# Pairing the residual adds on GpSimd and reordering three VectorE operations in a two-scan recurrent kernel

## The chip, the cores and the metric

One core of one Trainium2 chip. The metric is the device time of one execution in microseconds; the number given for a kernel is the median over its runs. The profile is that of one execution, taken by the hardware profiler.

## The reference, cut to what matters

Two recurrent layers, each with a residual connection, run over 32 time steps, 32 batch rows and 256 features, in float32. The first is a GRU, the second a FitzHugh-Nagumo oscillator that is advanced by one fourth-order Runge-Kutta step per time step and is driven by what the first layer gives.

```python
def cell(h, x):                       # GRU
    gi = x @ W_ih + b_ih;  gh = h @ W_hh + b_hh
    r = sigmoid(i_r + h_r);  z = sigmoid(i_z + h_z)
    n = tanh(i_n + r * h_n)
    h_new = (1 - z) * n + z * h

def _derivative(q, p, drive):         # oscillator
    dq = q - q**3 / 3 - p + drive + tanh(q) @ coupling.T + bias
    dp = EPSILON * (q + ALPHA - BETA * p)
# four derivatives per time step (Runge-Kutta), then q and p are clipped to [-20, 20]

x = x + GRU(initial=cond_2048, inputs=x)
x = x + oscillator(q0=cond_2048, p0=cond_2048, drive=x)   # the sequence of q
```

## The kernel before

Features lie on the 128 partitions. One time step of one layer is a tile of 128 x 64: two feature halves of 32 batch rows each. All engines' programs are written out by hand, instruction by instruction, and are held together by semaphores; there is no scheduler. Each engine runs its list strictly in order.

A loop body `body(i)`, i = 1 to 32, does two things at a time: the oscillator's step i - 1 in its four Runge-Kutta stages, s = 0 to 3, and the GRU's step i, whose pieces are threaded between the stages. A stage is a loop through four engines. `advance` (VectorE) makes the new point q from the coupling product in PSUM and the cubic term `cub`, and writes it to PSUM (`q1`, `q3` in the tile `ps_q_odd`, `q2` in `ps_q_even`, the last in SBUF as `qraw`). ScalarE takes its tanh into `t`. TensorE multiplies the high part of `t` with the coupling matrix (8 of 12 matmuls), while VectorE computes the low part `t2` (`tanh_rest`, line 579); TensorE then does the remaining 4 matmuls with `t2`, and VectorE can advance again.

What VectorE does between `tanh_rest` and the next `advance` is the cubic term (`cube`), the seed of the next product in PSUM, and pieces of the GRU and of the oscillator's second variable p:

- `recovery(r, ...)` adds stage r's share to p's sum. `recovery(0)` reads `hist_q` and `pacc_p` and writes `pacc_0`, all three in SBUF. `recovery(2)` reads `q2` from PSUM and `pacc_1` from SBUF.
- `candidate_point` (out: `npre`) reads `rh` in SBUF and `ps_i` in PSUM; ScalarE's `candidate` takes the tanh of it (`n`), and `new_share` (out: `nzb`) reads `z` and `n`, both in SBUF.
- `state` makes the new GRU state in `hist_h`; `add_drive` (out: `drive`) reads `hist_h` and `xbw`, both in SBUF. Its result goes into the seeds of the next step.

All of these but `tanh_rest` and `state` go through the helper `stt` at line 575 in the trace; they are told apart by tile names.

GpSimd (POOL) runs small tensor_tensor operations, all from SBUF to SBUF. Its list in a step begins each group with a wait for a `t2_ready`, so that its groups follow VectorE's `tanh_rest` of the stage. After `t2_ready[0]`: two adds `base_d` and one `base_q`; after `t2_ready[1]`: `kept_share` (out: `zh`) and the second `base_q`; after `t2_ready[2]`: `state_rest` (the low part of the GRU state, line 239, out: `h`), which TensorE needs in stage 2's tail, and then the residual add of the finished time step i - 2 into `outb` (line 261); after `t2_ready[3]`: in odd steps the GRU's residual add of two time steps (line 271, 128 x 128), in even ones the low part of a piece of x (line 275).

SyncE stores `outb` to HBM in pairs of time steps (line 187), when both of a pair have been added, and the last two time steps one by one. The last time step's add is VectorE's (line 745).

Of the kernel before, what the change touches and what calls it, by code (L numbers as in the profile page):

```python
# [46 lines left out]
def build(nc, x_in, cond_in, wih_in, whh_in, biases_in, coup_in, fbias_in, out):  # L47
    f32 = mybir.dt.float32
    f16 = mybir.dt.float16
    ALU = mybir.AluOpType  # L50
# [6 lines left out]
    with ctx:  # L57
# [82 lines left out]
        def at(t, width=W):  # L140
            return bass.ds(t * width, width)
# [27 lines left out]
        @block.sync  # L169
        def _(sp):  # L170

            sp.dma_start(cond[:, :], cond_in).then_inc(ld_state, 16)
            sp.dma_start(x[:, 0 : XFIRST * W], x_in[:, 0:XFIRST, :].rearrange("p t w -> p (t w)")).then_inc(ld_x0, 16)

            sp.wait_ge(brow_zero, 1)
            sp.dma_start(brow[0:P:32, :], biases_in).then_inc(ld_b, 16)
            sp.dma_start(wih[:, 0, :], wih_in[:, 0, :]).then_inc(ld_wih[0], 16)
            sp.dma_start(fbias[:, :], fbias_in).then_inc(ld_fb, 16)
            sp.dma_start(wih[:, 1, :], wih_in[:, 1, :]).then_inc(ld_wih[1], 16)
            for k in range(2):  # L180
                sp.dma_start(whh[:, k, :], whh_in[:, k, :]).then_inc(ld_whh[k], 16)
            sp.dma_start(coup[:, :, :], coup_in).then_inc(ld_coup, 16)
            sp.dma_start(x[:, XFIRST * W :], x_in[:, XFIRST:, :].rearrange("p t w -> p (t w)")).then_inc(ld_x, 16)

            for c in range(T // 2 - 1):
                sp.wait_ge(out_ready, 2 * c + 2)
                sp.dma_start(out[2 * c : 2 * c + 2, :, :].rearrange("o p w -> p o w"),
                             two(outb, c).rearrange("p (o w) -> p o w", o=2)).then_inc(stored, 16)
            for k in range(2):
                t_out = T - 2 + k  # L190
                sp.wait_ge(out_ready, t_out + 1)
                sp.dma_start(out[t_out : t_out + 1, :, :].rearrange("o p w -> p (o w)"), outb[:, at(t_out)]).then_inc(stored, 16)
            sp.wait_ge(stored, 16 * (T // 2 + 1))

        @block.gpsimd
        def _(pool):
            pool.memset(pick_both[:, :], 1.0).then_inc(picks, 1)
            pool.memset(brow[:, :], 0.0).then_inc(brow_zero, 1)
            pool.memset(pick_ih[:, :], 0.0).then_inc(picks0, 1)
            pool.memset(pick_hh[:, :], 0.0).then_inc(picks0, 1)  # L200
            pool.wait_ge(picks0, 2)
            for r in (0, 64):
                pool.memset(pick_ih[r : r + 32, :], 1.0).then_inc(picks, 1)
                pool.memset(pick_hh[r + 32 : r + 64, :], 1.0).then_inc(picks, 1)

            pool.wait_ge(ld_b, 16)
            pool.wait_ge(picks, 5)
            pool.tensor_scalar(brow_s[64:128, :], brow[64:128, :], WSCALE, None, ALU.mult).then_inc(brow_scaled, 1)
            pool.wait_ge(brow_scaled, 1)
            pool.wait_ge(hi_b, 1)  # L210
            pool.tensor_tensor(bsp[64:128, :], brow_s[64:128, :], bsp[64:128, :], ALU.subtract).then_inc(lo_b, 1)

            pool.wait_ge(ld_coup, 16)
            pool.wait_ge(lo_b, 1)
            pool.tensor_scalar(coup_s[:, :], coup[:, 1, :], WSCALE, None, ALU.mult).then_inc(coup_scaled, 1)
            pool.wait_ge(coup_scaled, 1)
            pool.wait_ge(hi_coup, 1)
            pool.tensor_tensor(cp2[:, 1, :], coup_s[:, :], cp1[:, 1, :], ALU.subtract).then_inc(lo_coup, 1)

            pool.wait_ge(g0_h1, 1)  # L220
            pool.tensor_tensor(h2[:, :], h_of(0), h1[:, :], ALU.subtract).then_inc(g0_h2, 1)

            def base_with_drive(s, i):
                pool.wait_ge(sp0_ready[s], i)
                pool.wait_ge(drive_ready, i)
                pool.tensor_tensor(base_d[s][:, :], sp0[s][:, :], drive[:, :], ALU.add).then_inc(base_d_ready[s], 1)  # L226

            def base_with_q0(s, i):
                pool.wait_ge(base_d_ready[s], i)
                pool.wait_ge(sq0_ready[s], i)  # L230
                pool.tensor_tensor(base_q[s][:, :], sq0[s][:, :], base_d[s][:, :], ALU.add).then_inc(base_q_ready[s], 1)  # L231

            def kept_share(i):
                pool.wait_ge(z_ready, i)
                pool.tensor_tensor(zh[:, :], z[:, :], h_of(i - 1), ALU.mult).then_inc(zh_ready, 1)

            def state_rest(i):
                pool.wait_ge(h1_ready, i)
                pool.tensor_tensor(h2[:, :], h_of(i), h1[:, :], ALU.subtract).then_inc(h2_ready, 1)  # L239

            def body(i, last_gru=False, last=False):
                first = i == 1

                pool.wait_ge(t2_ready[0], i)
                base_with_drive(2, i)
                base_with_drive(3, i)
                base_with_q0(2, i)

                pool.wait_ge(t2_ready[1], i)
                if not (first or last):  # L250
                    kept_share(i)
                base_with_q0(3, i)

                pool.wait_ge(t2_ready[2], i)
                if first:
                    kept_share(i)
                elif not (last_gru or last):
                    state_rest(i)
                if not first:
                    pool.wait_ge(y_ready, i // 2)  # L260
                    pool.tensor_tensor(outb[:, at(i - 2)], outb[:, at(i - 2)], hist_q[:, at(i - 2)], ALU.add).then_inc(out_ready, 1)
                if last:
                    return

                pool.wait_ge(t2_ready[3], i)
                if first:
                    state_rest(i)
                if i % 2 == 1:
                    c = (i - 1) // 2
                    pool.wait_ge(h_ready, i)  # L270
                    pool.tensor_tensor(two(outb, c), two(x, c), two(hist_h, c), ALU.add).then_inc(y_ready, 1)
                elif i // 2 + 1 < T // 2:
                    c = i // 2 + 1
                    pool.wait_ge(xhi_ready, i // 2)
                    pool.tensor_tensor(x_pair(c, 1), two(x, c).rearrange("p (t w) -> p t w", t=2), x_pair(c, 0),
                                       ALU.subtract).then_inc(xlo_ready, 1)

            steps(body)
# [294 lines left out]
        def _(dve):  # L573
# [68 lines left out]
            def candidate_point(i):  # L642
                dve.wait_ge(m_ready, i)
                stt(npre[:, :], rh[:, :], 0.5, ps_i[:, 0:W]).then_inc(npre_ready, 1)

            def new_share(i):

                dve.wait_ge(n_ready, i)
                dve.wait_ge(z_ready, i)
                stt(nzb[:, :], z[:, :], 1.0, n[:, :], ALU.subtract, ALU.mult).then_inc(nzb_ready, 1)  # L650
# [11 lines left out]
            def recovery(r, i, point, before, before_ready, dst, dst_ready):  # L662
                dve.wait_ge(before_ready, i)
                stt(dst, point, P_OF_Q[r], before, ALU.mult, ALU.add).then_inc(dst_ready, 1)

            def body(i, last_gru=False, last=False):
# [20 lines left out]
                advance(0, i, q1, q_ready[1])  # L687


                if not last:  # L690
                    recovery(0, i, q0(i), pacc_p[:, :], pacc_p_ready, pacc[0][:, :], pacc_ready[0])
                if not (first or last):
                    candidate_point(i)
                tanh_rest(1, i)
                cube(1, i, sq[:, :], q1)
                dve.wait_ge(base_q_ready[2], i)
# [15 lines left out]
                dve.wait_ge(base_q_ready[3], i)  # L712
                stt(base31[:, :], q1, BASE_OF_Q[3][1], base_q[3][:, :]).then_inc(base31_ready, 1)
                cube(2, i, sq[:, :], q2)
                if not last:
                    recovery(2, i, q2, pacc[1][:, :], pacc_ready[1], pacc[2][:, :], pacc_ready[2])
                advance(2, i, q3, q_ready[3])


# [1 line left out]
                stt(ps_other[:, 0:W], q2, BASE_OF_Q[3][2], base31[:, :]).then_inc(seed_ready[3], 1)  # L721
                if first:
                    new_share(i)
                    state(i)
                elif not last:
                    add_drive(i)
                tanh_rest(3, i)
                if not last:
                    dve.wait_ge(sq_ready[3], i)
# [2 lines left out]
                if not last:  # L732
                    dve.wait_ge(praw_ready, i)
                    dve.tensor_scalar(p0[:, :], praw, CLAMP - SHIFT, -CLAMP - SHIFT, ALU.min, ALU.max).then_inc(p0_ready, 1)  # L734
                advance(3, i, qraw[:, :], qraw_ready)
                if first:
                    add_drive(i)

            steps(body)
            dve.wait_ge(qraw_ready, T)  # L740
            dve.tensor_scalar(hist_q[:, at(T - 1)], qraw[:, :], CLAMP, -CLAMP, ALU.min, ALU.max).then_inc(q_ready[0], 1)
            dve.wait_ge(q_ready[0], T)
            dve.wait_ge(y_ready, T // 2)
            dve.wait_ge(out_ready, T - 1)
            dve.tensor_tensor(outb[:, at(T - 1)], outb[:, at(T - 1)], hist_q[:, at(T - 1)], ALU.add).then_inc(out_ready, 1)


# [29 lines left out]
```

## Time and profile before

| | |
|---|---|
| median of 3 runs | 167.44 us (167.21 to 167.5) |
| profiled execution, its own time | 167.21 us |
| its span, first to last instruction | 165.4 us |
| VectorE (DVE) busy | 152.4 us, 92% of the span, 940 instructions |
| TensorE matmul (PE) busy | 136.5 us, 83% |
| ScalarE (ACT) busy | 113.4 us, 69% |
| GpSimd (POOL) busy | 85.4 us, 52%, 267 instructions |
| chain that ended last, by engine | PE 52%, DVE 23%, ACT 11%, issue 7%, DMA 3% |

Busy time counts an instruction from its start to its end, and instructions of one engine overlap: a VectorE operation of 128 x 64 lasts about 0.22 us, but the next one can start about 0.13 us after it. So a busy share of 92% does not say how much room VectorE has; the distance from one start to the next does. The chain's shares are an average over the whole kernel; which engine ends a wait has to be read in each stage.

### The profile page before, as it was taken

The numbers are of one execution on the slowest core, as the hardware profiler recorded it, in microseconds if no ns is written. First come the engines' busy times: TensorE is split into PE (matmuls) and PEld (weight loads), VectorE is DVE, ScalarE is ACT, GpSimd is POOL, SyncE is SP. The second block draws the span as 40 slices with busy tenths as digits, with TensorE's granted clock in tenths as the row PEclk, the third lists the DMA queues.
The fourth block names the chain that finished last, engine by engine and source line by source line (L and its number), as shares of the span: only waits on it lengthen the run. The fifth ranks groups of instructions, "written<-read, shape, count | busy, mean of one in ns | idle before, by whom it ended". The sixth has DMA issues, their size and how long they took to land.

```text
span 165.4 us, 10891 instructions
## 1 busy us (share of the span) xinstructions
PE 136.5 (83%) x4100; PEld 124.4 (75%) x4100; DVE 152.4 (92%) x940; ACT 113.4 (69%) x631; POOL 85.4 (52%) x267
## 2 busy tenths in 40 slices
PE   0068999989989989989988998999999998999642
PEld 0067888878878888888887888988888887888531
DVE  1778899999999999999999999999999999999973
ACT  5765667777676766777777767686777767676640
POOL 4834356555545556555564555656465555555430
PEclk9999975585895675595585567558586569655555
DMA  3880000000000000000000000000000000000000
GB/s 76 289 341 6 6 6 15 11 6 20 4 18 6 20 4 7 21 4 22 6 20 2 20 4 20 8 4 22 6 20 4 16 6 20 6 8 20 4 16 18
DMA packets 5724, 4.67 MB, mean 28 GB/s; under 512 B 4772, under 2 KB 4900, under 8 KB 5672
## 3 DMA queue, kind: packets, MB, share of 16 engines
q1 hardware_dynamic: 5672, 3.98, 8.0%
q8 instruction: 32, 0.52, 1.4%
q14 instruction: 20, 0.16, 0.3%
HBM read 2.93 MB, written 1.05 MB: 24 GB/s over the span
## 4 chain that ended last, share of the span: by engine, by line
PE 52%; DVE 23%; ACT 11%; issue 7%; DMA 3%; SPq 2%; DVEq 0%
PE ps_c_first L285 17%; PE ps_c_other L285 14%; ACT t L439 8%; PE ps_r L285 6%; DVE ps_q_odd L575 5%; PE ps_i L285 5%; PE ps_z L285 4%; DMA whh<-whh_dram 3%; DVE ps_c_other L575 3%; PE ps_h L285 3%; DVE ps_q_even L575 3%; ACT sp L429 3%; DVE cub L575 2%; DVE ps_c_first L575 2%; DVE p L734 2%
## 5 line engine op out<-in xcount | busy, mean ns | idle before, releaser
L285 PE MATMUL ps_c_first<-t,cp 128*128 128x32 bf16 (+1 forms) x768 | 35.1, 187 | 12.3 <-ACT t L439 10.3
L285 PEld LDWEIGHTS ps_c_first<-t,cp 128*128 128x128 f16 x768 | 28.2, 104 | 18.7 <-ACT t L439 14.7
L285 PE MATMUL ps_c_other<-t,cp 128*128 128x32 bf16 (+1 forms) x768 | 35.0, 188 | 4.4 <-ACT t L439 2.6
L285 PEld LDWEIGHTS ps_c_other<-t,cp 128*128 128x128 f16 x768 | 28.3, 104 | 9.4 <-ACT t L439 5.7
L226 POOL TENSOR_TENSOR base_d<-sp,drive 128x64 f32<-128x64 f32 x64 | 19.1, 319 | 24.1 <-DVE t L579 24.1
L579 DVE TENSOR_TENSOR t<-t 128x64 f16<-128x64 f32 x128 | 28.8, 225 | 2.7 <-ACT t L439 0.7
L439 ACT ACTIVATE t<-ps_q_odd 128x64 f32<-128x64 f32 x64 | 14.3, 223 | 15.6 <-DVE ps_q_odd L575 13.4
L429 ACT ACTIVATE sp<-p 128x64 f32<-128x64 f32 x64 | 15.7, 247 | 10.3 <-DVE p L734 10.3
L285 PE MATMUL ps_r<-xhl,wih 128*128 128x32 f16 x384 | 15.2, 183 | 8.6 <-DVE wih L575 8.5
L285 PE MATMUL ps_r<-h,whh 128*128 128x32 f16 x384 | 20.3, 187 | 0.9 <-DVE whh L575 0.9
L231 POOL TENSOR_TENSOR base_q<-sq,base_d 128x64 f32<-128x64 f32 x64 | 20.5, 321 | 1.0 <-ACT sq L429 0.6
L285 PE MATMUL ps_z<-xhl,wih 128*128 128x32 f16 x384 | 19.8, 183 | 0.0
L285 PEld LDWEIGHTS ps_r<-xhl,wih 128*128 128x128 f16 x384 | 12.5, 101 | 8.7 <-issue 8.5
L239 POOL TENSOR_TENSOR h<-hist_h,h 128x64 f16<-128x64 f32 x30 | 9.2, 306 | 18.5 <-DVE t L579 17.1
L285 PE MATMUL ps_h<-h,whh 128*128 128x32 f16 x384 | 18.7, 187 | 0.0
L439 ACT ACTIVATE t<-ps_q_even 128x64 f32<-128x64 f32 x32 | 7.1, 223 | 15.3 <-DVE ps_q_even L575 15.3
L285 PEld LDWEIGHTS ps_r<-h,whh 128*128 128x128 f16 x384 | 15.0, 103 | 1.0 <-issue 1.0
L285 PE MATMUL ps_z<-h,whh 128*128 128x32 f16 x384 | 15.5, 185 | 0.0
L575 DVE SCALAR_TENSOR_TENSOR ps_q_odd<-ps_c_first,cub 128x64 f32<-128x64 f32 x64 | 14.9, 233 | 0.6 <-PE ps_c_first L285 0.3
L285 PE MATMUL ps_i<-xhl,wih 128*128 128x32 f16 x384 | 15.3, 184 | 0.0
L285 PEld LDWEIGHTS ps_h<-h,whh 128*128 128x128 f16 x384 | 15.0, 103 | 0.1
L429 ACT ACTIVATE sq<-hist_q 128x64 f32<-128x64 f32 x62 | 14.9, 240 | 0.0
(100 smaller groups left out, 403.0 us busy)
## 6 DMA issues: line engine op xcount, KB each, us to landing
out_dram<-outb SPq DMA_DIRECT2D x15, 64.0 KB, 1.6
x<-x_dram SPq DMA_DIRECT2D x1, 896.0 KB, 8.0
wih<-wih_dram SPq DMA_DIRECT2D x2, 384.0 KB, 3.4
whh<-whh_dram SPq DMA_DIRECT2D x2, 384.0 KB, 5.8
coup<-coup_dram SPq DMA_DIRECT2D x1, 256.0 KB, 6.3
x<-x_dram SPq DMA_DIRECT2D x1, 128.0 KB, 2.3
out_dram<-outb SPq DMA_DIRECT2D x2, 32.0 KB, 1.5
cond<-cond_dram SPq DMA_DIRECT2D x1, 32.0 KB, 1.8
```

The source lines that it names most:

```text
L226: pool.tensor_tensor(base_d[s][:, :], sp0[s][:, :], drive[:, :], ALU.add).then_inc(base_d_ready[s], 1)
L231: pool.tensor_tensor(base_q[s][:, :], sq0[s][:, :], base_d[s][:, :], ALU.add).then_inc(base_q_ready[s], 1)
L239: pool.tensor_tensor(h2[:, :], h_of(i), h1[:, :], ALU.subtract).then_inc(h2_ready, 1)
L285: return pe.matmul(ps[:, half * B : (half + 1) * B], w[:, k, tile * P : (tile + 1) * P], mov, start=start, stop=True, skip_group_check=True)
L429: return act.activation(out_, in_, ACT.Copy, scale=scale, bias=shift)
L439: act.activation(t[:, :], point, ACT.Tanh).then_inc(t_ready[s], 1)
L575: return dve.scalar_tensor_tensor(out_, in0, scalar, in1, op0, op1)
L579: dve.tensor_tensor(t2[:, :], t[:, :], t1, ALU.subtract).then_inc(t2_ready[s], 1)
L734: dve.tensor_scalar(p0[:, :], praw, CLAMP - SHIFT, -CLAMP - SHIFT, ALU.min, ALU.max).then_inc(p0_ready, 1)
```

## The change

Four edits, in the engines' written order:

- GpSimd's residual add goes from one 128 x 64 add per step (i = 2 to 32) to one 128 x 128 add of a pair in the odd steps i = 3 to 31, in the same place (behind `state_rest`), and one 128 x 64 add in the last step. The semaphore `out_ready` now counts pairs, and the waits of SyncE and VectorE on it follow.
- In stage 0's tail, `candidate_point` goes ahead of `recovery(0)` (steps 2 to 31).
- In stage 2's tail, `add_drive` goes into the place of `recovery(2)`, ahead of `advance(2)`, and `recovery(2)` goes behind the seed of stage 3, into the place of `add_drive` (steps 2 to 31).
- In step 1 alone, `add_drive` goes ahead of `advance(3)`, and `recovery(2)` behind `new_share`.

```diff
             for c in range(T // 2 - 1):
-                sp.wait_ge(out_ready, 2 * c + 2)
+                sp.wait_ge(out_ready, c + 1)
...
@@ gpsimd, behind state_rest
-                if not first:
-                    pool.wait_ge(y_ready, i // 2)
-                    pool.tensor_tensor(outb[:, at(i - 2)], outb[:, at(i - 2)], hist_q[:, at(i - 2)], ALU.add).then_inc(out_ready, 1)
                 if last:
+                    pool.wait_ge(y_ready, T // 2)
+                    pool.tensor_tensor(outb[:, at(T - 2)], outb[:, at(T - 2)], hist_q[:, at(T - 2)], ALU.add).then_inc(out_ready, 1)
                     return
+                if i % 2 == 1 and i >= 3:
+                    c = (i - 3) // 2
+                    pool.wait_ge(y_ready, c + 1)
+                    pool.tensor_tensor(two(outb, c), two(outb, c), two(hist_q, c), ALU.add).then_inc(out_ready, 1)
...
@@ vector, behind advance(0)
+                if not (first or last):
+                    candidate_point(i)
                 if not last:
                     recovery(0, i, q0(i), pacc_p[:, :], pacc_p_ready, pacc[0][:, :], pacc_ready[0])
-                if not (first or last):
-                    candidate_point(i)
                 tanh_rest(1, i)
...
                 cube(2, i, sq[:, :], q2)
+                if not (first or last):
+                    add_drive(i)
+                advance(2, i, q3, q_ready[3])
+
+
+                dve.wait_ge(base31_ready, i)
+                stt(ps_other[:, 0:W], q2, BASE_OF_Q[3][2], base31[:, :]).then_inc(seed_ready[3], 1)
+                if first:
+                    new_share(i)
                 if not last:
                     recovery(2, i, q2, pacc[1][:, :], pacc_ready[1], pacc[2][:, :], pacc_ready[2])
-                advance(2, i, q3, q_ready[3])
-
-
-                dve.wait_ge(base31_ready, i)
-                stt(ps_other[:, 0:W], q2, BASE_OF_Q[3][2], base31[:, :]).then_inc(seed_ready[3], 1)
-                if first:
-                    new_share(i)
+                if first:
                     state(i)
-                elif not last:
-                    add_drive(i)
                 tanh_rest(3, i)
...
+                if first:
+                    add_drive(i)
                 advance(3, i, qraw[:, :], qraw_ready)
-                if first:
-                    add_drive(i)
```

## Rows read from the trace of the kernel before

**Rows 1.** Chain of waits, step 13, stage 2 to 3: start us, us, engine tile.
```profile
73.42 0.56 PE ps_c_first L285 x12
...
74.27 0.23 ACT t L439
```
**Rows 2.** Timeline of VectorE, step 13, stage 0 to 1: start us, us, engine line.
```profile
71.88 0.22 DVE L575 SCALAR_TENSOR_TENSOR pacc<-hist_q,pacc_p 128x64 f32<-128x64 f32 x1
72.02 0.21 DVE L575 SCALAR_TENSOR_TENSOR npre<-rh,ps_i 128x64 f32<-128x64 f32 x1
72.26 0.23 DVE L579 TENSOR_TENSOR t<-t 128x64 f16<-128x64 f32 x1
...
72.66 0.30 DVE L575 SCALAR_TENSOR_TENSOR nzb<-z,n 128x64 f32<-128x64 f32 x1
72.89 0.22 DVE L575 SCALAR_TENSOR_TENSOR ps_q_even<-ps_c_other,cub 128x64 f32<-128x64 f32 x1
```
**Rows 3.** Timeline of GpSimd over the same stretch.
```profile
71.97 0.32 POOL L231 TENSOR_TENSOR base_q<-sq,base_d 128x64 f32<-128x64 f32 x1
72.56 0.32 POOL L235 TENSOR_TENSOR zh<-z,hist_h 128x64 f32<-128x64 f32 x1 [0.28 <-DVE t L579]
72.84 0.32 POOL L231 TENSOR_TENSOR base_q<-sq,base_d 128x64 f32<-128x64 f32 x1
```
**Rows 4.** Groups of VectorE by shape: count, busy us, mean ns, idle before.
```profile
L575 DVE SCALAR_TENSOR_TENSOR nzb<-z,n 128x64 f32<-128x64 f32 x32 | 9.4, 295 | 0.0
```
**Rows 5.** Timelines of VectorE and GpSimd in step 1, stage 0 to 1.
```profile
15.24 0.35 DVE L575 SCALAR_TENSOR_TENSOR pacc<-qinit,pacc_p 128x64 f32<-128x64 f32 x1
...
14.92 0.59 POOL L226 TENSOR_TENSOR base_d<-sp,drive 128x64 f32<-128x64 f32 x2
```
**Rows 6.** Timelines of VectorE and GpSimd in step 20, the same place.
```profile
104.18 0.21 DVE L575 SCALAR_TENSOR_TENSOR pacc<-hist_q,pacc_p 128x64 f32<-128x64 f32 x1
...
104.20 0.37 POOL L231 TENSOR_TENSOR base_q<-sq,base_d 128x64 f32<-128x64 f32 x1
```
**Rows 7.** Timeline of VectorE, step 13, stage 2 to 3.
```profile
73.68 0.21 DVE L575 SCALAR_TENSOR_TENSOR cub<-sq,ps_q_even 128x64 f32<-128x64 f32 x1
73.81 0.22 DVE L575 SCALAR_TENSOR_TENSOR pacc<-ps_q_even,pacc 128x64 f32<-128x64 f32 x1
74.01 0.23 DVE L575 SCALAR_TENSOR_TENSOR ps_q_odd<-ps_c_first,cub 128x64 f32<-128x64 f32 x1
...
74.28 0.21 DVE L575 SCALAR_TENSOR_TENSOR drive<-hist_h,xbw 128x64 f32<-128x64 f32 x1
74.53 0.23 DVE L579 TENSOR_TENSOR t<-t 128x64 f16<-128x64 f32 x1
```
**Rows 8.** Timeline of GpSimd over the same stretch.
```profile
73.77 0.31 POOL L239 TENSOR_TENSOR h<-hist_h,h 128x64 f16<-128x64 f32 x1 [0.60 <-DVE t L579]
74.03 0.32 POOL L261 TENSOR_TENSOR outb<-outb,hist_q 128x64 f32<-128x64 f32 x1
```
**Rows 9.** Groups of GpSimd by shape: the residual add of two time steps.
```profile
L271 POOL TENSOR_TENSOR outb<-x,hist_h 128x128 f32<-128x128 f32 x16 | 7.3, 454 | 7.6 <-DVE t L579 7.6
```
**Rows 10.** Timelines of GpSimd and VectorE in step 31, stage 2.
```profile
156.82 0.32 POOL L261 TENSOR_TENSOR outb<-outb,hist_q 128x64 f32<-128x64 f32 x1 [0.53 <-DVE t L579]
...
156.92 0.22 DVE L575 SCALAR_TENSOR_TENSOR pacc<-ps_q_even,pacc 128x64 f32<-128x64 f32 x1
157.12 0.23 DVE L575 SCALAR_TENSOR_TENSOR ps_q_odd<-ps_c_first,cub 128x64 f32<-128x64 f32 x1
```
**Rows 11.** Timeline of VectorE, end of step 1.
```profile
19.21 0.22 DVE L575 SCALAR_TENSOR_TENSOR qraw<-ps_c_other,cub 128x64 f32<-128x64 f32 x1 [0.39 <-PE ps_c_other L285]
...
19.60 0.23 DVE L575 SCALAR_TENSOR_TENSOR ps_c_first<-p,drive 128x64 f32<-128x64 f32 x1
```
**Rows 12.** Timelines of GpSimd and VectorE in the setup.
```profile
3.69 2.13 POOL L208 TENSOR_SCALAR brow_s<-brow 64x768 f32<-64x768 f32 x1 [1.36 <-DMA brow<-biases_dram]
...
4.82 0.21 DVE L579 TENSOR_TENSOR t<-t 128x64 f16<-128x64 f32 x1
```
**Rows 13.** Timeline of TensorE's weight loads, step 13, tail of stage 2.
```profile
74.21 0.18 PEld L285 LDWEIGHTS ps_r<-h,whh 128*128 128x128 f16 x4
```

More of the change, by code:

```diff
@@ L189, in _ @@
             for k in range(2):
+                sp.wait_ge(out_ready, T // 2 + k)
                 t_out = T - 2 + k
-                sp.wait_ge(out_ready, t_out + 1)
                 sp.dma_start(out[t_out : t_out + 1, :, :].rearrange("o p w -> p (o w)"), outb[:, at(t_out)]).then_inc(stored, 16)
@@ L714, in body @@
                 cube(2, i, sq[:, :], q2)
-                if not last:
-                    recovery(2, i, q2, pacc[1][:, :], pacc_ready[1], pacc[2][:, :], pacc_ready[2])
+                if not (first or last):
+                    add_drive(i)
                 advance(2, i, q3, q_ready[3])
@@ L723, in body @@
                     new_share(i)
+                if not last:
+                    recovery(2, i, q2, pacc[1][:, :], pacc_ready[1], pacc[2][:, :], pacc_ready[2])
+                if first:
                     state(i)
-                elif not last:
-                    add_drive(i)
                 tanh_rest(3, i)
@@ L734, in body @@
                     dve.tensor_scalar(p0[:, :], praw, CLAMP - SHIFT, -CLAMP - SHIFT, ALU.min, ALU.max).then_inc(p0_ready, 1)
-                advance(3, i, qraw[:, :], qraw_ready)
                 if first:
                     add_drive(i)
+                advance(3, i, qraw[:, :], qraw_ready)
             steps(body)
@@ L743, in _ @@
             dve.wait_ge(y_ready, T // 2)
-            dve.wait_ge(out_ready, T - 1)
+            dve.wait_ge(out_ready, T // 2)
             dve.tensor_tensor(outb[:, at(T - 1)], outb[:, at(T - 1)], hist_q[:, at(T - 1)], ALU.add).then_inc(out_ready, 1)
```

## The prediction

> **What bounds the kernel now.** I read the chain of waits first, then the timelines of VectorE and GpSimd side by side over one step, since all edits lie on these two. In the chain the reader is to see the loop of a stage: the coupling product starts at 73.42 [rows 1], `advance(2)` follows at 74.01 [rows 7], the tanh at 74.27 [rows 1]. From `advance(1)` at 72.89 [rows 2] to `advance(2)` is 1.12 us, and four such rounds make a step of some 4.6 us. There is no slack in a round, so what delays an `advance` or a `tanh_rest` that feeds it is paid in full, in 30 steps. What lies between is free as long as VectorE is done when TensorE is.
>
> The second thing to see is how far apart VectorE's starts are. As a rule 0.13 to 0.14 us: `cub` 73.68, `pacc` 73.81 [rows 7]; `pacc` 71.88, `npre` 72.02 [rows 2]. Where it is more, VectorE waits: after `npre` 0.24 us (for the tanh), after `recovery(2)` 0.20 us (for the product) [rows 2, 7]. One exception has nothing to wait for: `nzb` starts at 72.66, 0.40 behind `tanh_rest` at 72.26, which is three slots for the three instructions from there on [rows 2], so its inputs were there; yet it lasts 0.30 us (mean of 32: 295 ns [rows 4]) and the next instruction starts 0.23 later. Just then GpSimd runs `zh`, from 72.56 to 72.88 [rows 3], and VectorE goes on at 72.89. `npre`, as fully beside GpSimd's `base_q` of 71.97 to 72.29, lasts 0.21 [rows 2, 3]. The difference: `nzb` has both inputs in SBUF, `npre` one in PSUM. So I read: **a VectorE operation with two SBUF inputs stands until a GpSimd add that was there first is over.**
>
> Two more rows say who is first. In step 1 `recovery(0)` starts at 15.24; of GpSimd's two adds from 14.92 to 15.51 [rows 5] the second, at 0.32 each, starts at 15.19, 0.05 ahead. VectorE's lasts 0.35 instead of the 0.22 of `pacc` in step 13 [rows 2]: it lost 0.13, what is missing from a slot of 0.14 to 15.51. In step 20 the same operation starts at 104.18 and GpSimd's at 104.20, 0.02 behind: VectorE has its 0.21, and GpSimd's lasts 0.37 instead of 0.32 [rows 6, 3]. In step 13 GpSimd comes 0.09 behind and nobody loses [rows 2, 3].
>
> **The change part by part.** All sums are in the profiled execution's time, 167.21 us, which is the lowest of the three runs; their median is 0.23 above it.
>
> *`add_drive` ahead of `advance(2)`.* Both its inputs are in SBUF; `recovery(2)`, whose place it takes, had one in PSUM. It starts where that started, 73.81. GpSimd's low part of the state (line 239) starts at 73.77, 0.04 ahead, and ends at 74.08 [rows 8]. Then `drive` stands to 74.08, and `advance(2)`, which now starts at 74.01, comes right behind, as the instruction behind `nzb` did: plus 0.07. Nothing hides it: TensorE is done at 74.01. Both positions hang on the `tanh_rest` before, so it recurs in steps 2 to 30: 29 x 0.07 = 2.0 us. From below the term is nothing (VectorE first: 73.81 + 0.13 is before 74.01); the trace has a lead of 0.05 (GpSimd first) and of -0.02 (VectorE first), and 0.04 lies next to the former, so I take 0.07. Its two waits now also stand ahead of `advance(2)`; by the code the state is made right behind `advance(1)` and `xbw` a step earlier, so neither is late, and if one were, the whole stage would be.
>
> *Step 31* has no line 239 operation; there the residual add comes first, at 156.82, now a pair. The nearest row for its length is the GRU's pair add, 0.45 [rows 9]. It is 0.10 ahead of the slot at 156.92 [rows 10] and holds until 157.27 instead of 157.12: plus 0.15, once.
>
> *`recovery(0)` behind `npre`.* It moves from 71.88 to 71.88 + 0.13 = 72.01 [rows 2]. `base_q`, which was 0.09 behind it, is now 0.04 ahead and ends at 72.29 [rows 3]. `recovery(0)` stands until then, and `tanh_rest` starts at 72.29 rather than 72.26: plus 0.03. It passes on whole: `nzb` is three slots behind `tanh_rest`, `zh` starts on `tanh_rest`'s end, and `advance(1)` starts when `zh` is over [rows 2, 3], so all move together. 30 x 0.03 = 0.9 us. From below nothing (VectorE first); from above 0.04 in steps where the gap was 0.10.
>
> *`candidate_point` earlier* brings `n` earlier by one slot. `nzb` did not wait for it, so the gain is nothing, and a slot of 0.13 in each step at most if it had waited.
>
> *`recovery(2)` behind the seed* sits where `drive` sat, at 74.28, with 0.25 to the next start [rows 7], of which 0.13 is a slot and the rest a wait for the tanh of 74.27 + 0.23 [rows 1]. It is hidden, and PSUM input keeps it out of GpSimd's way.
>
> *Pairing the adds.* GpSimd loses 31 adds of 0.32 [rows 8] and gets 15 of 0.45 [rows 9] and one of 0.32: 9.9 - 7.1 = 2.8 us less busy, worth nothing by itself, since GpSimd idles (0.60 ahead of line 239 [rows 8]). The pair add runs 74.03 + 0.45 = 74.48, still ahead of `tanh_rest` at 74.53 [rows 7], which has two SBUF inputs; were it 0.1 later, that cover would be gone and the stage would wait for it. The stores leave 0.13 later, mid-kernel, and nobody waits for them; the last two are as before. Semaphore counts cost nothing.
>
> *Step 1.* `drive` goes into the 0.39 us in which VectorE waits for the product, and the seed at 19.60 can follow `qraw` at 19.21 [rows 11] one slot behind: at most 0.25 earlier, and I take 0.2, as the tanh of `qraw` is not ready much sooner.
>
> Sum: 2.0 + 0.15 + 0.9 - 0.2 = 2.9 us; 167.21 + 2.9 = 170.1. A median is more likely a little above than at the lowest run, so **170.2 us**, against 167.44 some 1.6% slower.
>
> In the setup a VectorE operation with two SBUF inputs at 4.82 lasts 0.21, a normal time, in the middle of a GpSimd tensor_scalar of 3.69 to 5.82 [rows 12]. The Trainium skill, "SBUF — State Buffer", section "Who interferes with whom", has it that such an operation and any GpSimd instruction that reads SBUF exclude each other, and that whichever issues first keeps the ports for its whole length. This row disagrees (by the rule it had stood until 5.82), while rows 2 to 6 agree. By the rule's words GpSimd's lead of 0.04 decides both places, and the sum stays 2.9 with hardly a doubt; by the setup's row alone both would cost nothing.
>
> **The rivals.**
>
> *VectorE is first in both places* (not slower). The place is the 0.04 by which GpSimd leads; the point of decision lies somewhere between a lead of 0.05 and -0.02. For it: two hundredths of a microsecond would do, and GpSimd's recorded starts need not be when it reads. Against: the row with nearly this lead went to GpSimd. Then `drive` costs a slot and is hidden, and GpSimd stands: as in step 20, where `base_q` ended 104.57, 0.39 behind VectorE's start, line 239 would end at some 73.81 + 0.38 = 74.19, just ahead of the weights that go with it at 74.21 [rows 13]. What is left is step 1's gain: 167.21 - 0.2 = 167.0 to 167.4 for a median.
>
> *Only one of the two places stands*: with `recovery(0)` alone 167.21 + 0.9 - 0.2 = 167.9; with `drive` alone 167.21 + 2.15 - 0.2 = 169.2. For it: the leads are equal to a hundredth, but one of the GpSimd operations writes 16-bit. Against: the same.
>
> *The pair add inherits the port.* It starts at 74.03, before line 239 ends [rows 8]; if it holds VectorE on, `advance(2)` comes at 74.48 in 14 odd steps, 0.40 later again: 170.1 + 5.6 = 175.7. Against: at 72.84 `base_q` had also started before `zh` was over, and `nzb`'s successor still ran at 72.89 [rows 2, 3].
>
> *The earlier `n` and `drive` pay* (faster): one slot of 0.13 in the GRU's path, were that ever last, 30 x 0.03 or so: 166.3. Against: no wait for either in rows 2 and 7.
>
> **How the numbers follow.** Forecast 0.70, one place only 0.13, VectorE first 0.10, inherited port 0.03, faster 0.04. The range takes in the first two and stops short of the others: 167.9 (one place) to 170.9 (0.04 in the second place in every step, and half a microsecond of spread between runs). Less than 0.2%, about 0.33 us, can't be told from no change. Slower: 0.70 + 0.13 + 0.03 = 0.86; of VectorE first 0.09 falls within 0.2% and 0.01 faster, so same 0.09, faster 0.05.
>
> **What would show it.** In the changed profile `drive` should last about 0.35 and the `recovery(0)` group about 0.35, line 239 unchanged at 0.31, and `advance(2)` come as line 239 ends. If these two are at 0.22 and GpSimd's operations at 0.37 or more, VectorE was first. `recovery(2)` should keep its 0.22, `nzb` its 0.30. The prediction is wrong if the two operations lengthen and the step does not.

## The result and the profile after

The changed kernel takes 170.05 us (median of 5 runs, 169.77 to 170.68), the kernel before 167.44 beside it: a ratio of 1.0158 (95% interval 1.0137 to 1.0179). It is slower by 2.6 us. Its profiled execution took 169.58 us with a span of 167.8, against 167.21 and 165.4: 2.37 us more, which is what the traces can explain.

Busy times and chain of the changed kernel, from the page of its profile:

```profile
PE 138.4 (82%) x4100; PEld 125.0 (74%) x4100; DVE 155.5 (93%) x940; ACT 111.8 (67%) x631; POOL 83.2 (50%) x252
...
DVE 39%; PE 34%; ACT 11%; issue 10%; DMA 3%; SPq 2%; DVEq 0%
```

VectorE has as many instructions as before, and they last 3.1 us longer; GpSimd is 2.2 us less busy (its residual adds are 2.7 us shorter in sum, near the 2.8 of the prediction, but they overlapped their neighbours, and busy time counts an overlap once). In the chain VectorE goes from 23% to 39% and TensorE from 52% to 34%: work that used to be done while TensorE computed is now last. The groups by shape (count, busy us, mean ns) say which:

```profile
L578 DVE SCALAR_TENSOR_TENSOR drive<-hist_h,xbw 128x64 f32<-128x64 f32 x31 | 10.8, 347 | 0.3 <-issue 0.3
L578 DVE SCALAR_TENSOR_TENSOR pacc<-hist_q,pacc_p 128x64 f32<-128x64 f32 x30 | 10.3, 344 | 0.0
L578 DVE SCALAR_TENSOR_TENSOR nzb<-z,n 128x64 f32<-128x64 f32 x32 | 9.3, 292 | 0.0
...
L239 POOL TENSOR_TENSOR h<-hist_h,h 128x64 f16<-128x64 f32 x30 | 9.2, 308 | 18.8 <-DVE t L582 13.5 <-ACT h L432 4.4 <-ACT xhl L432 0.9
L266 POOL TENSOR_TENSOR outb<-outb,hist_q 128x128 f32<-128x128 f32 x15 | 6.8, 454 | 0.5 <-DVE t L582 0.5
```

`drive` and the group of `recovery(0)` last about 0.35 us, where they lasted 0.21 and 0.22 [rows 2, 7]; GpSimd's operations have their old lengths [rows 8, 9], `nzb` its old stand [rows 4].

Step 13, stage 2 to 3, of the changed kernel, VectorE and then GpSimd (start us, us), to be read against [rows 7, 8]:

```profile
74.63 0.21 DVE L578 SCALAR_TENSOR_TENSOR cub<-sq,ps_q_even 128x64 f32<-128x64 f32 x1
74.76 0.35 DVE L578 SCALAR_TENSOR_TENSOR drive<-hist_h,xbw 128x64 f32<-128x64 f32 x1
75.03 0.22 DVE L578 SCALAR_TENSOR_TENSOR ps_q_odd<-ps_c_first,cub 128x64 f32<-128x64 f32 x1
...
75.30 0.21 DVE L578 SCALAR_TENSOR_TENSOR pacc<-ps_q_even,pacc 128x64 f32<-128x64 f32 x1
75.54 0.23 DVE L582 TENSOR_TENSOR t<-t 128x64 f16<-128x64 f32 x1
...
74.72 0.30 POOL L239 TENSOR_TENSOR h<-hist_h,h 128x64 f16<-128x64 f32 x1 [0.60 <-ACT h L432]
74.99 0.46 POOL L266 TENSOR_TENSOR outb<-outb,hist_q 128x128 f32<-128x128 f32 x1
```

GpSimd starts at 74.72, `drive` 0.04 behind it at 74.76. Line 239 is over at 75.02 or 75.03, and there `advance(2)` starts: 0.40 behind `cub`, where it was 0.33 before [rows 7]. The pair add had started at 74.99, and still VectorE went on. `recovery(2)` in its new place is free: `tanh_rest` follows 0.24 behind it, 0.25 behind `drive` before.

TensorE is not what became slower here. Its product for this `advance(2)` takes as long as before [rows 1]:

```profile
74.38 0.55 PE L288 MATMUL ps_c_first<-t,cp 128*128 128x32 bf16 x12
```

It is over at 74.93, and `advance(2)` starts 0.10 later; before, the product was over at 73.98 and `advance(2)` followed at 74.01.

One step of the same kernel shows the counterpart. In the 12th, GpSimd's line 239 waits for ScalarE and starts only after `drive` and `advance(2)` have started:

```profile
70.14 0.22 DVE L578 SCALAR_TENSOR_TENSOR drive<-hist_h,xbw 128x64 f32<-128x64 f32 x1
70.35 0.23 DVE L578 SCALAR_TENSOR_TENSOR ps_q_odd<-ps_c_first,cub 128x64 f32<-128x64 f32 x1
...
70.39 0.30 POOL L239 TENSOR_TENSOR h<-hist_h,h 128x64 f16<-128x64 f32 x1 [0.89 <-ACT xhl L432]
```

`drive` is not lengthened there, and `advance(2)` comes 0.21 behind its start, where step 13 has 0.27.

Step 13 again, stage 0 to 1, against [rows 2, 3]:

```profile
72.81 0.21 DVE L578 SCALAR_TENSOR_TENSOR npre<-rh,ps_i 128x64 f32<-128x64 f32 x1
72.94 0.37 DVE L578 SCALAR_TENSOR_TENSOR pacc<-hist_q,pacc_p 128x64 f32<-128x64 f32 x1
73.23 0.21 DVE L582 TENSOR_TENSOR t<-t 128x64 f16<-128x64 f32 x1
...
73.84 0.22 DVE L578 SCALAR_TENSOR_TENSOR ps_q_even<-ps_c_other,cub 128x64 f32<-128x64 f32 x1
...
72.91 0.32 POOL L231 TENSOR_TENSOR base_q<-sq,base_d 128x64 f32<-128x64 f32 x1
```

`base_q` is now 0.03 ahead, over at 73.23, and `tanh_rest` starts at 73.23.

To see what each stage lost I took the starts of the `advance` operations from the timelines and added up the distances over steps 2 to 32: stage 0 is from `qraw` to `advance(0)`, and so on. With the time to the first `advance`, step 1 and the tail the columns add up to the span (us):

| | to first advance | step 1 | stage 0 | stage 1 | stage 2 | stage 3 | tail | span |
|---|---|---|---|---|---|---|---|---|
| before | 15.10 | 4.11 | 37.49 | 36.03 | 34.63 | 35.46 | 2.60 | 165.4 |
| changed | 15.25 | 4.34 | 37.28 | 36.55 | 36.79 | 34.98 | 2.59 | 167.8 |
| difference | +0.15 | +0.23 | -0.21 | +0.52 | +2.16 | -0.48 | 0 | +2.4 |

The 0.15 ahead of the first `advance` has no edit in it; over the first eight experiments below that column lies between 14.8 and 16.1.

### The profile page after: what moved, and what is told of

It reads as the page before. It is cut to its first block, busy times and chain, and to the rows that moved or that the text cites. A ratio compares the mean times of both kernels' runs of the same rounds, so it can differ in the third digit from the quotient of the medians.

```text
span 167.8 us, 10876 instructions
## 1 busy us (share of the span) xinstructions
PE 138.4 (82%) x4100; PEld 125.0 (74%) x4100; DVE 155.5 (93%) x940; ACT 111.8 (67%) x631; POOL 83.2 (50%) x252
## 4 chain that ended last, share of the span: by engine, by line
DVE 39%; PE 34%; ACT 11%; issue 10%; DMA 3%; SPq 2%; DVEq 0%
PE ps_c_first L288 12%; PE ps_c_other L288 9%; ACT t L442 7%; DVE ps_q_odd L578 6%; DVE cub L578 5%; PE ps_r L288 4%; DMA whh<-whh_dram 3%; DVE ps_q_even L578 3%; DVE nzb L578 3%; ACT sp L432 3%; DVE pacc L578 3%; PE ps_h L288 3%; PE ps_i L288 2%; DVE ps_c_other L578 2%; DVE hist_h L658 2%
```

## The experiments

Two explanations were set against each other. **Port**: a VectorE operation with two SBUF inputs stands until a GpSimd operation that was there first is done. **Order**: `add_drive` is dear ahead of `advance(2)` by its own waits, whatever GpSimd does. Each experiment's ratio is to the kernel before on the same chip; the changed kernel's is 1.0158.

**1. Stage 2 undone.**

```diff
@@ from the changed kernel
                 cube(2, i, sq[:, :], q2)
-                    add_drive(i)
+                    recovery(2, ...)
                 advance(2, i, q3, q_ready[3])
...                                        # behind the seed of stage 3
-                    recovery(2, ...)
+                    add_drive(i)
                 tanh_rest(3, i)
```

> The changed kernel with the stage 2 edit undone in steps 2 to 31: recovery(2) ahead of advance(2) again, add_drive behind the seed. Theory port (a VectorE operation with two SBUF inputs stands until a GpSimd add that was there first is over): in the changed kernel's trace advance(1) to advance(2) is 1.187 us against 1.118 before, and advance(2) to qraw 1.118 against 1.133, so 0.055 net; 29 x 0.055 + 0.16 for step 31 = 1.75 us come back: 168.3 us, drive at 0.22, recovery(0) still at 0.35. Rival order (add_drive is dear ahead of advance because it brings waits of its own, whatever GpSimd does): the same 168.3; this run sizes the term for both.

Measured: 1.0046 (1.0021 to 1.0070), times 167.44 is 168.2. Stage 2's sum is 34.69, as before; stage 3's 35.51, so the 0.48 that the changed kernel had gained there is gone with the loss. The stage 2 edit is worth some 70% of the loss: 1.0158 - 1.0046 = 1.1%, 1.9 us, by the two intervals uncertain by 0.3%. Both explanations expected this time (168.3); the run only sizes the term.

**2. Stage 0 undone.**

```diff
@@ from the changed kernel
-                    candidate_point(i)
                     recovery(0, ...)
+                    candidate_point(i)
```

> The changed kernel with the stage 0 edit undone: recovery(0) ahead of candidate_point again. Theory port: recovery(0) is back ahead of base_q, lasts 0.22 instead of 0.34, and advance(0) to advance(1) goes from 1.176 us to 1.152: 30 x 0.024 = 0.7 us come back, 169.35 us, drive still at 0.35. Rival order: recovery(0) brings no wait that it had not before, so only a slot's place changes: 170.05.

Measured: 1.0106 (1.0080 to 1.0132), 169.2 us. The two groups (count, busy us, mean ns):

```profile
L578 DVE SCALAR_TENSOR_TENSOR drive<-hist_h,xbw 128x64 f32<-128x64 f32 x31 | 10.9, 351 | 0.3 <-issue 0.3
L578 DVE SCALAR_TENSOR_TENSOR pacc<-hist_q,pacc_p 128x64 f32<-128x64 f32 x30 | 6.7, 224 | 0.1
```

`recovery(0)` is back at 224 ns and stage 1 at 36.11; `drive` is still at 351. Order, which had 170.05, does not explain this; what it leaves out is that the operation's length changed.

**3. Pair adds alone.** The kernel before with GpSimd's pair adds and the semaphore counts of the change.

```diff
@@ from the kernel before
-  # gpsimd: outb[:, at(i - 2)] += hist_q, each step
+  # gpsimd: two(outb, c) += two(hist_q, c), odd steps
```

> The kernel before with the pair adds on GpSimd and their semaphore counts alone; VectorE's order as before. Theory port: the pair add is over at 74.48 in the old clock, 0.05 ahead of the next VectorE operation with two SBUF inputs, so it costs nothing: 167.4 us, within 0.3. Rival pairs (the longer add runs into VectorE or holds the state's low part up): up to 14 x 0.05 = 0.7 us more, 168.1; seen by a tanh_rest of stage 3 that lasts longer than 0.23.

Measured: 1.0005 (0.9982 to 1.0029). The pair adds cost nothing. They do lengthen `drive`, to 250 ns on average and some 0.29 in odd steps, since the pair add is still under way then; but `drive` stands in its old place, ahead of a wait for the tanh, and nobody notices. Step 13, VectorE and then GpSimd:

```profile
74.41 0.29 DVE L578 SCALAR_TENSOR_TENSOR drive<-hist_h,xbw 128x64 f32<-128x64 f32 x1
74.66 0.23 DVE L582 TENSOR_TENSOR t<-t 128x64 f16<-128x64 f32 x1
...
74.16 0.46 POOL L266 TENSOR_TENSOR outb<-outb,hist_q 128x128 f32<-128x128 f32 x1
```

`tanh_rest` comes 0.25 behind `drive`, as before [rows 7]. A stand of this size costs time ahead of `advance(2)` and none here.

**4. GpSimd as busy, but only writing.** VectorE's order is the changed kernel's.

```diff
@@ state_rest, steps 2 to 30, from the changed kernel
-                pool.tensor_tensor(h2[:, :], h_of(i), h1[:, :], ALU.subtract).then_inc(h2_ready, 1)
+                    pool.memset(h2w[:, :], 0.0).then_inc(h2_ready, 1)     # h2w: 128 x 256, holds h2
```

> The changed kernel, VectorE's order untouched, in which GpSimd's low part of the GRU state (line 239, steps 2 to 30) is replaced by a memset of 128 x 256 at the same place with the same waits and about the same length: GpSimd is as busy there, but reads nothing. The low part of the state is left out of the product from step 2 on. Theory port: drive at 0.22, advance(1) to advance(2) back at 1.12, 29 x 0.055 = 1.6 us less than the changed kernel: 168.45; step 31 and recovery(0) as in the changed kernel. Rival order: add_drive and its waits stand where they stood, so 170.05. If writing is enough to hold VectorE: also 170.05, with drive at 0.35 still.

Measured: 1.0059 (1.0039 to 1.0078), 168.4 us. Step 13, VectorE and then GpSimd:

```profile
73.70 0.21 DVE L582 SCALAR_TENSOR_TENSOR cub<-sq,ps_q_even 128x64 f32<-128x64 f32 x1
73.82 0.22 DVE L582 SCALAR_TENSOR_TENSOR drive<-hist_h,xbw 128x64 f32<-128x64 f32 x1
74.03 0.23 DVE L582 SCALAR_TENSOR_TENSOR ps_q_odd<-ps_c_first,cub 128x64 f32<-128x64 f32 x1
...
73.77 0.31 POOL L243 MEMSET h<- 128x256 f16 x1 [0.58 <-DVE t L586]
```

GpSimd is there 0.05 ahead and stays 0.31 us, `drive` lies in the middle of it and lasts 0.22, `advance(2)` comes 0.33 behind `cub` as before. Nothing of VectorE's order was touched. This decides: order falls. What holds VectorE is something that GpSimd's add does and its memset does not; the memset reads nothing. The Trainium skill, "SBUF — State Buffer", section "Who interferes with whom", has it that reading is what counts: a VectorE operation with two SBUF inputs contends with a GpSimd instruction that reads SBUF and not with one that only writes; here the trace agrees.

**5. `add_drive` ahead of `advance(2)`, but early.**

```diff
@@ from the changed kernel
-        q1, q2, q3 = ..., ps_q_odd[:, 0:W]
+        q1, q2, q3 = ..., ps_q_odd[:, W : 2 * W]        # q3 in columns of its own
...
                 tanh_rest(2, i)
+                    add_drive(i)
+                    cube(2, i, sq[:, :], q2)
                 ... base31 ...
-                cube(2, i, sq[:, :], q2)
-                    add_drive(i)
                 advance(2, i, q3, q_ready[3])
```

> The changed kernel with add_drive still ahead of advance(2), but two slots earlier, right behind tanh_rest, and base31 in the slot where add_drive stood (q3 gets columns of its own, since base31 now reads q1 later). The number of VectorE instructions between tanh_rest and advance(2) and their waits are the same. Theory port: add_drive now starts some 0.24 us ahead of GpSimd's add instead of 0.04 behind it, lasts 0.22, GpSimd loses nothing; advance(1) to advance(2) back at 1.12, 29 x 0.055 + 0.16 = 1.75 us less than the changed kernel: 1.004 to 1.005 of the kernel before. Rival order (add_drive ahead of advance is dear in itself): no gain, 1.0158.

Measured: 1.0045 (1.0014 to 1.0075). The groups of `drive` and of GpSimd's operation behind it:

```profile
L578 DVE SCALAR_TENSOR_TENSOR drive<-hist_h,xbw 128x64 f32<-128x64 f32 x31 | 6.9, 224 | 0.3 <-issue 0.3
L239 POOL TENSOR_TENSOR h<-hist_h,h 128x64 f16<-128x64 f32 x30 | 9.2, 305 | 18.7 <-DVE t L582 15.9 <-ACT h L432 2.0 <-ACT xhl L432 0.9
```

Both have their short lengths, and stage 2's sum is 34.70. The same instruction with the same waits, still ahead of `advance(2)`, is free 0.26 us earlier.

**6. GpSimd reading one input.**

```diff
@@ state_rest, steps 2 to 30, from the changed kernel
-                pool.tensor_tensor(h2[:, :], h_of(i), h1[:, :], ALU.subtract).then_inc(h2_ready, 1)
+                    pool.tensor_scalar(h2[:, :], h_of(i), 0.0, None, ALU.mult).then_inc(h2_ready, 1)
```

> The changed kernel in which GpSimd's low part of the GRU state (steps 2 to 30) is a tensor_scalar of one SBUF input (the state times zero) instead of a tensor_tensor of two; so the low part of the state is left out of the product from step 2 on. It reads SBUF, but through one operand. If any GpSimd read holds a VectorE operation of two SBUF inputs: drive at about 0.35, the time as the changed kernel's, 1.0158 of the kernel before. If it takes two inputs on both sides, as the setup's row under a tensor_scalar looks: drive at 0.22 and 1.6 us less, 1.006. I lean to the second, 6 to 4, on that one row.

Measured: 1.0058 (1.0035 to 1.0081): the time that I leaned to, for another reason. Steps 13 and 14, VectorE's `drive` and what follows, and GpSimd's operation:

```profile
73.97 0.22 DVE L581 SCALAR_TENSOR_TENSOR drive<-hist_h,xbw 128x64 f32<-128x64 f32 x1
74.18 0.23 DVE L581 SCALAR_TENSOR_TENSOR ps_q_odd<-ps_c_first,cub 128x64 f32<-128x64 f32 x1
...
73.95 0.47 POOL L242 TENSOR_SCALAR h<-hist_h 128x64 f16<-128x64 f32 x1 [0.62 <-DVE t L585]
...
78.57 0.29 DVE L581 SCALAR_TENSOR_TENSOR drive<-hist_h,xbw 128x64 f32<-128x64 f32 x1
78.79 0.22 DVE L581 SCALAR_TENSOR_TENSOR ps_q_odd<-ps_c_first,cub 128x64 f32<-128x64 f32 x1
...
78.55 0.37 POOL L242 TENSOR_SCALAR h<-hist_h 128x64 f16<-128x64 f32 x1 [0.62 <-DVE t L585]
```

With GpSimd 0.02 ahead it goes either way. In 22 of 29 steps VectorE stands, as at 78.57, but only for 0.08, and `advance(2)` starts at 78.79 while GpSimd's operation lasts until 78.92. In the other 7 `drive` is at 0.21 to 0.22, and in most of these GpSimd stands instead, as at 73.95, with 0.47 in place of 0.37. So my lean, that one input does not hold VectorE at all, was wrong; it holds it for part of its length, and that part ends about when TensorE is done, so that stage 2 loses little (35.25 against 34.63, and 0.16 of that is step 31, where `drive` meets the pair add as in the changed kernel). The same section of the Trainium skill ("SBUF — State Buffer", "Who interferes with whom") has it that the first keeps the ports for its whole instruction; that agrees with the adds here and not with this tensor_scalar, whose record goes on 0.13 us after VectorE has gone on.

**7. Step 1 alone** (a single run).

```diff
@@ from the kernel before, step 1
+                    add_drive(i)
                 advance(3, i, qraw[:, :], qraw_ready)
-                    add_drive(i)
```

> The kernel before with only step 1's add_drive moved ahead of advance(3). The prediction had it hidden in a wait of advance(3) for the product, and 0.2 us gained. Theory issue (in step 1 VectorE's instructions were late by themselves there, with nothing to wait for, as the chain's piece of 0.43 us marked issue says): add_drive starts some 0.48 us behind the operation ahead of it, where advance(3) started before, and then stands until GpSimd's pair add is over; advance(3) comes 0.2 later, the next step's seed follows it 0.25 sooner, and the sum of step 1 and step 2's first stage stays within 0.05 us. Rival (the wait was for the product): add_drive starts 0.13 behind the operation ahead of it.

Measured: 167.21 us, span 165.4. The end of step 1, VectorE and then GpSimd:

```profile
18.78 0.22 DVE L734 TENSOR_SCALAR p<-ps_q_even 128x64 f32<-128x64 f32 x1
19.27 0.42 DVE L575 SCALAR_TENSOR_TENSOR drive<-hist_h,xbw 128x64 f32<-128x64 f32 x1 [0.27 <-issue]
19.62 0.21 DVE L575 SCALAR_TENSOR_TENSOR qraw<-ps_c_other,cub 128x64 f32<-128x64 f32 x1
...
19.16 0.45 POOL L271 TENSOR_TENSOR outb<-x,hist_h 128x128 f32<-128x128 f32 x1
```

`drive` starts 0.49 behind the operation ahead of it, though the trace shows nothing that it waits for. In the kernel before `qraw`, in this place, came 0.61 behind the same operation (18.60 to 19.21); in every kernel of the record the instruction in this place of step 1, whichever it is, comes 0.48 to 0.61 behind. Why is not shown. `drive` then meets GpSimd's 128 x 128 add and stands 0.2. Step 1 takes 4.34 instead of 4.11, and step 2's first stage gives it back (1.21 instead of 1.44).

**8 and 11. The candidate in PSUM.** The kernel before already has one stand in every step, that of `nzb`. Here `n` goes to free columns of the tile `ps_r`, with a semaphore from TensorE that keeps the bank's users in order, so that `nzb` has one SBUF input.

```diff
@@ from the kernel before
+        n_ps = ps_r[:, W : 2 * W]
...
+                act.wait_ge(xr_ready, min(i, T - 2))
-                act.activation(n[:, :], npre[:, :], ACT.Tanh, ...)
+                act.activation(n_ps, npre[:, :], ACT.Tanh, ...)
...
-                stt(nzb[:, :], z[:, :], 1.0, n[:, :], ALU.subtract, ALU.mult)
+                stt(nzb[:, :], z[:, :], 1.0, n_ps, ALU.subtract, ALU.mult)
```

> The kernel before with the candidate n written to PSUM (free columns of the tile ps_r, with one more semaphore for the bank's order) in place of SBUF, so that nzb has one SBUF input. Theory port: nzb lasts 0.22 instead of 0.30 though zh is under way, and its slot is 0.13 instead of 0.23. What it is worth: in step 32, which has no nzb, advance(0) to advance(2) takes 1.135 + 1.133 against 1.153 + 1.118 in the steps with it, so the stand of nzb is hardly last: 30 x 0.003 = 0.1 us, no change that can be told (0.998 to 1.001). Rival (a stand always costs its full length, 0.08 to 0.1 us): 30 x 0.09 = 2.7 us less, 0.984.

> The kernel before with the candidate n in PSUM once more, since 0.9979 with an interval of 0.9953 to 1.0004 leaves open whether it is faster. By the stage sums of its trace (142.92 us for steps 2 to 32 against 143.61) it is 0.6 us: 0.9965. If what step 32's stages say holds, 0.1 us: 0.9995.

Measured: 0.9979 (0.9953 to 1.0004) and 0.9973 (0.9947 to 1.0000). The group of `nzb`, and step 13:

```profile
L578 DVE SCALAR_TENSOR_TENSOR nzb<-z,ps_r 128x64 f32<-128x64 f32 x31 | 6.5, 208 | 0.0
...
73.61 0.21 DVE L578 SCALAR_TENSOR_TENSOR nzb<-z,ps_r 128x64 f32<-128x64 f32 x1
73.81 0.23 DVE L578 SCALAR_TENSOR_TENSOR ps_q_even<-ps_c_other,cub 128x64 f32<-128x64 f32 x1
```

The stand of 0.09 is gone from every `nzb`, and the kernel gains some 0.25%, 0.4 us, at the edge of what the intervals tell, not the 2.7 us of 30 stands; between 0.9965 and 0.9995, the two values expected for the second run, its interval does not decide. `advance(1)` waits for TensorE nearly as long: stage 1's sum falls by 0.94 to 35.09, some 0.03 a step of the 0.09, and stage 2's rises by 0.36 to 34.99.

**12. That, and the pair adds.** Both edits of experiments 3 and 8 together, on the kernel before.

> The candidate n in PSUM and the pair adds of the change, VectorE's order as in the kernel before: the one part of the change that cost nothing, with the one stand of VectorE that the kernel before had taken away. Pairs were 1.0005 (0.9982 to 1.0029) alone, so the same 0.9965 by the stage sums, 0.9995 by step 32's.

Measured: 0.9975 (0.9954 to 0.9995), 166.69 us beside 167.21. By its interval this one is faster than the kernel before, by a quarter of a per cent; pairs alone gave 1.0005 and the candidate alone 0.9979 and 0.9973, which puts the gain down to the candidate in PSUM.

**9 and 10. A last point in PSUM too.** Stage 0's tanh reads `qraw` in SBUF and lasts 0.26 us, the others read PSUM and last 0.22. Tried with a second write of the point, alone and with experiment 8's edit:

```diff
@@ from the kernel before
-                advance(3, i, qraw[:, :], qraw_ready)
+                advance(3, i, qps, qps_ready)       # PSUM, for the tanh
+                stt(qraw[:, :], ps_c[3][:, 0:W], STEP[3] / WSCALE, cub[:, :], op1=ALU.subtract).then_inc(qraw_ready, 1)
...
-  # seeds of stage 1 ahead of advance(0)
+  # first seed of stage 1 behind tanh_rest(0), second behind recovery(0)
```

> Not part of the dispute: can what the traces show of the loop be used. In the kernel before the tanh of stage 0 reads qraw in SBUF and lasts 0.256 us, those of stages 1 to 3 read PSUM and last 0.223. Here VectorE writes the last point twice, first to PSUM for the tanh, then to SBUF as qraw for the rest; the two seeds of stage 1 move behind tanh_rest and behind recovery(0). Expected by the loop's durations: 31 x 0.033 = 1.0 us less if the extra VectorE slot (0.13) is hidden in stage 0, 0.994 of the kernel before. Rival: VectorE is full there; the extra slot delays tanh_rest or advance(0) by 0.1 in each step, 3 us more, 1.018.

> The former together with the candidate n in PSUM. If both gains are last in their stages they add up: 0.6 us of n (by the stage sums of its trace, 142.92 against 143.61) and 1.0 of the tanh, 0.990 of the kernel before; if the extra VectorE slot pushes recovery(0) beside GpSimd's base_q (its start would come from 0.09 ahead of it to about level), up to 30 x 0.03 of it is lost again: 0.996.

Measured: 1.0239 (1.0186 to 1.0291) and 1.0219 (1.0184 to 1.0254). The first is beyond its rival's 1.018, the second far from both of its forecasts. Stage 0 of a step in the first of them, VectorE:

```profile
75.46 0.23 DVE L577 SCALAR_TENSOR_TENSOR ps_q_even<-ps_c_other,cub 128x64 f32<-128x64 f32 x1
75.61 0.21 DVE L577 SCALAR_TENSOR_TENSOR qraw<-ps_c_other,cub 128x64 f32<-128x64 f32 x1
...
75.87 0.19 DVE L677 TENSOR_SCALAR hist_q<-qraw 128x64 f32<-128x64 f32 x1
...
76.35 0.23 DVE L577 SCALAR_TENSOR_TENSOR cub<-ps_q_even,hist_q 128x64 f32<-128x64 f32 x1
...
76.68 0.23 DVE L577 SCALAR_TENSOR_TENSOR ps_q_odd<-ps_c_first,cub 128x64 f32<-128x64 f32 x1
```

The clamp of the point comes one slot later, with it ScalarE's square, and `cub` waits for that: `advance(0)` is 1.22 us behind the first write of the point, against 1.17 in step 13 of the kernel before. VectorE has no room there. By the stage sums 2.2 of the 3.9 us more are in stage 0 and 0.95 in stage 1, whose seeds moved; what these consist of was not followed.

## Why the prediction came out as it did, step by step

- **`drive` stands behind line 239**: 29 x 0.07 and 0.15 in step 31, 2.15 us. Measured in stage 2: 2.16. Experiments 4 and 5 show the cause, and experiment 1 its size. In step 31 `drive` stood behind the pair add, as predicted (stage 2 of that step takes 1.27 us instead of 1.12).
- **`recovery(0)` stands behind `base_q`**: predicted 0.9 us, measured 0.52. The mechanism was right (experiment 2), the size was not: the step that failed is "it passes on whole", and with it "is paid in full" for what delays a `tanh_rest`. Over steps 2 to 31 `tanh_rest` was late by 0.82 us in sum, about what was said, but it is then shorter (0.21 instead of 0.23), and from `tanh_rest` to `advance(1)` are 73.84 - 73.23 = 0.61 us, where [rows 2] have 0.63; that gave 0.30 back. In a few steps `base_q` also came earlier, so that the stand was shorter or none.
- **Stage 3**: predicted unchanged, measured 0.48 less. A term was missing: what comes behind a stand gives some of it back, so "paid in full" failed here too. `advance(2)` behind the stand lasts 0.22 instead of the 0.23 of [rows 7], 0.012 less on average, which is 0.36 of the 0.48; the rest is no more than the spread of that sum between the kernels without the stand (35.34 to 35.58, experiments 9 and 10 left aside). In experiment 4, without the stand, it lasts 0.23 again and stage 3's sum is 35.39. With `nzb`'s stand taken away (experiment 8) the reverse is seen: `advance(1)` goes from 0.22 [rows 2] to 0.23 and stage 2's sum is 0.36 longer. So the net price of `drive`'s stand is some 0.055 per step and not 0.07 (an estimate: 2.16 - 0.48 - 0.15 for step 31, over 29 steps, is 0.053). What in VectorE makes the following instruction shorter is not shown.
- **Step 1**: predicted 0.2 us less, measured 0.02 more (0.23 - 0.21). The step that failed is "`drive` goes into the 0.39 us in which VectorE waits for the product". I took the releaser in brackets [rows 11] for the cause. The chain of waits of the kernel before has it otherwise (start us, us, what):

```profile
18.48 0.30 PE ps_c_other L285 x4
18.78 0.43 issue
19.21 0.07 DVE qraw L575
```

  The product was done at 18.78, and 0.43 us of issue followed. Experiment 7 shows that the gap belongs to the place in VectorE's program and not to `qraw` and its wait: `drive`, put there, is late too, 0.49 behind the operation ahead of it. What makes the place late stays open.
- **Pairing costs nothing; `n` and `drive` earlier gain nothing; `recovery(2)` is hidden**: so they came for pairing (experiment 3), for `drive` (experiment 5, with it early, 1.0045; experiment 1, with it late, 1.0046) and for `recovery(2)` (rows of step 13). No run moves `n` without `recovery(0)`, so its nothing is not shown apart. The rival of an inherited port did not happen: `advance(2)` starts at 75.03 though the pair add had started at 74.99.
- **Who is first**: the lead of 0.04 went to GpSimd in 27 of the 29 steps from 2 to 30; in the 12th there was no race. In one step of the changed kernel, the 21st, VectorE came a little earlier against it, and the rival's picture is there, `drive` at its old length and GpSimd's operation at 0.39:

```profile
112.33 0.21 DVE L578 SCALAR_TENSOR_TENSOR drive<-hist_h,xbw 128x64 f32<-128x64 f32 x1
...
112.31 0.39 POOL L239 TENSOR_TENSOR h<-hist_h,h 128x64 f16<-128x64 f32 x1 [0.52 <-ACT h L432]
```

  With experiment 6 this puts the point of decision at a lead of about 0.02 us, so the forecast stood on two hundredths. The setup's row, by which both places would have cost nothing, is one of a tensor_scalar and did not hold for the adds, which are tensor_tensor.
- **The sum**: 2.9 us forecast, 2.37 in the profiled execution and 2.6 in the medians. That it agrees so well is in part luck, since the errors partly cancel: 0.38 too much for `recovery(0)` and 0.48 for the missing give-back, 0.22 too little for step 1, and 0.15 ahead of the first `advance` that no edit explains.

## What to carry to other kernels

When a VectorE operation is moved, look up what GpSimd does at the new place: if the operation has two SBUF inputs and GpSimd reads SBUF, it may stand until GpSimd's add is done, and that cost nothing ahead of a wait and most of the delay (0.055 of 0.07) ahead of the instruction that the loop hangs on. Such a stand is seen in the profile as an operation longer than others of its shape with no wait ahead of it; in these runs it went away when one input lay in PSUM, when the operation started clearly earlier than GpSimd's, and when GpSimd only wrote. Before counting on a gap as cover, read in the chain whether it is a wait or issue: the issue gap of step 1 stayed where it was and covered nothing.

## What the runs showed of the hardware that was not expected

- A GpSimd tensor_scalar with one input held VectorE for 0.08 us only and was recorded 0.13 us longer than that; a tensor_tensor held it to its end (0.13 us, `drive` at 0.35).
- The loser of the race stands, whichever it is: GpSimd's line 239 went from 0.31 to 0.39 (one step), its tensor_scalar from 0.37 to 0.47 (six steps, one of them 0.45).
- The instruction behind a stand is 0.01 to 0.02 us shorter than the same instruction elsewhere (`advance(2)`, `tanh_rest`); of the 0.07 that `drive`'s stand delays `advance(2)`, some 0.055 is paid.
- In step 1 VectorE's instruction stream is late at a fixed place of the program (0.43 us of issue in the chain of the kernel before), with no wait that the profile shows.
